# Dividing the local probabilities on VectorE instead of GpSimd in a two-layer attention kernel

### Which function is being tuned?

```python
def local_attn(x, Wqkv, Wout):                  # W = 64, H = 8, DH = 64
    q, k, v = map(towin, jnp.split(x @ Wqkv.T, 3, axis=-1))
    ke, ve = (expand(k), expand(v))             # own window and both neighbours
    sim = jnp.einsum('bhnid,bhnjd->bhnij', q, ke) * SCALE
    sim = jnp.where(valid[None, None, :, None, :], sim, -1000000000.0)
    attn = jax.nn.softmax(sim, axis=-1)
    o = jnp.einsum('bhnij,bhnjd->bhnid', attn, ve)
    ...
    return o @ Wout.T

x = _layernorm(x + _L0_attn_ref(x, ...), axis=-1)
x = _layernorm(x + _L0_ffn_ref(x, ...), axis=-1)   # light = local_attn(_ln(x, ...)), and heavy_attn
```

### What was edited?

GpSimd's two multiplications per head (128 x 768 and 128 x 128, with the reciprocals broadcast) are gone. VectorE multiplies each of a head's four blocks by its column of reciprocals, in place, one step after the reciprocal for the first head of a pair and two steps after it for the second. Each multiplication is counted, so that TensorE waits for four per head rather than two.

```diff
--- before.py
+++ after.py
@@ GpSimd @@
-                            if "prev" in has:
-
-                                for h in range(H2):
-                                    probs_h = pls[h % 4]
-                                    pool.wait_ge(s_lrec, H2 // 2 * prevs + h // 2 + 1)
-                                    wide = probs_h[:, 0:3 * 2 * P].rearrange("p (j c) -> p j c", j=3)
-                                    nc.gpsimd.tensor_tensor(wide, wide, recl[:, h, 0:3].rearrange("p (j a) -> p j a", a=1)
-                                                            .broadcast_to([P, 3, 2 * P]), ALU.mult).then_inc(s_lnorm, 1)
-                                    ends = probs_h[:, 3 * 2 * P:]
-                                    nc.gpsimd.tensor_tensor(ends, ends, recl[:, h, 3:4].broadcast_to([P, P]), ALU.mult).then_inc(s_lnorm, 1)
@@ VectorE, after the tiles of a step @@
+                                    if "prev" in has and 4 * m + k in (33, 34, 41, 42, 49, 50, 57, 58):
+
+                                        n, late = divmod(4 * m + k - 33, 8)
+                                        h = 2 * n + late
+                                        dve.wait_ge(s_lrec, H2 // 2 * prevs + n + 1)
+                                        for block_ in range(4):
+                                            piece = pls[h % 4][:, 2 * P * block_:min(2 * P * (block_ + 1), 2 * HALF)]
+                                            nc.vector.tensor_scalar(piece, piece, recl[:, h, block_:block_ + 1], None,
+                                                                    ALU.mult).then_inc(s_lnorm, 1)
@@ TensorE, transposes T @@
-                                    pe.wait_ge(s_lnorm, 2 * (H2 * prevs + h + 1))
+                                    pe.wait_ge(s_lnorm, 4 * (H2 * prevs + h + 1))
```

### Where does the old version spend its time?

How to read it: one execution, slowest core, us unless ns; L and a number is a source line. 1 busy time by engine, 2 the same in 40 slices (tenths; PEclk the granted TensorE clock), 3 DMA queues, 4 the chain that set the end, 5 groups by cost and what they waited for, 6 DMA issues and landing times. The chain is left out here.

```text
span 4626.1 us, 77021 instructions
## 1 busy us (share of the span) xinstructions
PE 4301.7 (93%) x27200; PEld 2689.2 (58%) x27200; DVE 3322.3 (72%) x6508; ACT 2417.2 (52%) x5160; POOL 1298.9 (28%) x1367
## 2 busy tenths in 40 slices
PE   4899999999999999999999999999998789999998
PEld 2355555555555555555555555555554468888887
DVE  5576777677777767677767777667777858887875
ACT  1555555555555555555555555555555434444433
POOL 1122222222222222222222222222221234344343
PEclk7899999999999999999999999999998889999998
DMA  4222222222222222222222222222110112122221
GB/s 134 86 66 65 65 65 70 68 70 68 70 66 65 65 65 66 71 74 65 65 65 70 72 70 72 70 65 65 61 44 15 36 38 80 65 65 80 65 69 60
DMA packets 192670, 307.41 MB, mean 66 GB/s; under 512 B 40420, under 2 KB 80292, under 8 KB 192294
## 3 DMA queue, kind: packets, MB, share of 16 engines
q1 hardware_dynamic: 190358, 301.95, 20.4%
q10 hardware_dynamic: 1936, 0.53, 0.1%
HBM read 182.52 MB, written 117.71 MB: 65 GB/s over the span
## 5 line engine op out<-in xcount | busy, mean ns | idle before, releaser
L837 DVE TENSOR_REDUCE nmax<-PS 128x2 f32<-128x1024 f32 x1024 | 1247.1, 1220 | 370.5 <-PE PS L1103 369.0
L722 ACT ACTIVATE probs<-PS 128x1024 f32<-128x1024 f32 x1024 | 1047.8, 1023 | 638.3 <-PE PS L1088 637.5
L676 POOL TENSOR_TENSOR pl_own<-pl_own,recl 128x768 f32<-128x768 f32 x192 | 282.7, 1472 | 1042.5 <-DVE recl L901 1042.5
L947 PE MATMUL PS<-probs,vx 128*17 128x512 f32 x4096 | 552.1, 611 | 0.0
L1088 PE MATMUL PS<-qs,ks 50*128 50x512 f32 x2048 | 517.3, 500 | 33.8 <-ACT probs L722 29.4
L1103 PE MATMUL PS<-ks,qs 48*128 48x512 f32 x2048 | 449.0, 433 | 78.9 <-DVE nmax L837 58.0
L1088 PEld LDWEIGHTS PS<-qs,ks 50*128 50x128 f32 x2048 | 195.9, 184 | 363.4 <-issue 277.3
L708 ACT ACTIVATE pl_own<-PS,nml 128x256 f32<-128x256 f32 (+1 forms) x768 | 337.4, 451 | 132.6 <-DVE nml L848 69.2
L1103 PEld LDWEIGHTS PS<-ks,qs 48*128 48x128 f32 x2048 | 199.3, 190 | 162.4 <-DVE nmax L837 108.4
L1303 ACT ACTIVATE ph<-PS,nmh 128x257 f32<-128x257 f32 x256 | 118.2, 475 | 322.4 <-DVE nmh L1335 322.4
L636 POOL TENSOR_TENSOR xn<-xn,b_o 128x1024 f32<-128x1024 f32 x32 | 75.5, 2359 | 620.9 <-DMA xn<-in_x_dram 620.9
(11 more groups left out here) (240 smaller groups left out, 9067.0 us busy)
## 6 DMA issues: line engine op xcount, KB each, us to landing
parts_d<-parts SPq DMA_DIRECT2D x256, 256.0 KB, 2.0
qs<-parts_d SPq DMA_DIRECT2D x768, 64.0 KB, 2.2
ks<-parts_d SPq DMA_DIRECT2D x768, 64.0 KB, 2.2
xT_s<-in_xT_dram SPq DMA_DIRECT2D x32, 512.0 KB, 3.8
xn<-in_x_dram SPq DMA_DIRECT2D x32, 512.0 KB, 4.0
norm_d<-xn SPq DMA_DIRECT2D x32, 512.0 KB, 2.6
light_d<-x SPq DMA_DIRECT2D x32, 512.0 KB, 3.4
probs<-norm_d SPq DMA_DIRECT2D x32, 512.0 KB, 4.8
```

Source lines behind the costliest of these rows:

```text
L676: nc.gpsimd.tensor_tensor(wide, wide, recl[:, h, 0:3].rearrange("p (j a) -> p j a", a=1) .broadcast_to([P, 3, 2 * P]), ALU.mult).then_inc( ...
L722: nc.scalar.activation(probs[:, 2 * (n % 3):2 * (n % 3) + 2, :], PS[:, 2:4, :], ACT.Exp).then_inc(s_p, 1)
L837: nc.vector.reduce_max(top[:, u // 2 % 4, u % 2, :], PS[:, into:into + 2, :], AX.X, negate=True).then_inc(s_max, 1)
L947: ins = nc.tensor.matmul(PS[32 * r:32 * r + W1, PV_BANK, :], vx[par][:, t, 4 * hg + r, :], probs[:, 2 * ((32 * curs + 2 * m + r // 2) % 3) ...
```

### How fast was the old version?

| what | of the profiled execution |
|---|---|
| its own time / its span | 4627.82 us / 4626.1 us |
| mean granted TensorE clock | 0.972 |
| TensorE busy | 4301.7 us (93%) |
| VectorE busy | 3322.3 us (72%) |
| ScalarE busy | 2417.2 us (52%) |
| GpSimd busy | 1298.9 us (28%) |
| GpSimd, division, three blocks (L676), pl_own / xn | 282.7 us, 1472 ns each / 95.4 us, 1491 ns each |
| matmuls of L1103, idle before them | 78.9 us, of it 58.0 us until the maximum L837 ended |
| weight loads of L1103, idle before them | 162.4 us, of it 108.4 us until the maximum L837 ended |
| ScalarE's exponentials L722, idle before them | 638.3 us, of it 637.5 us until TensorE's L1088 ended |

### What was predicted before the run?

TensorE and VectorE were taken as nearly full where the change acts, TensorE waiting for VectorE's maxima; 3.0 us a sequence over 30 sequences adds 90 us to 4621, giving 4711 us, range 4655 to 4790 us.

### What happened to the run time?

Slower: a run takes 2.3% more time than it did.

The change made the kernel slower: 4728.04 us, median of 4 runs (4720.51 to 4734.15), against 4623.17 us for the kernel before in the same session (4616.47 to 4627.93). The ratio is 1.0227, with a 95% interval of 1.0205 to 1.025, so about 105 us were added.

A forecast was written before the change was run, and what follows sets the result against it.

The forecast's parts named there:

- A head's four multiplications cost VectorE about 1.05 us: On VectorE: 347 ns per 256 columns, 281 ns per 128, neighbours overlapping about 70 ns; 2.1 us a period, 8.4 a sequence.
- The maximum after the first head's four comes 1.05 us late, the next one 2.1 us late, and TensorE stalls on it: On VectorE, running without a gap: maxima come 1.05 and 2.1 us late, and TensorE stalls before its next score tile.
- The delay per period: Waits followed through the periods: 1.2 us in the first, 0.8 in each of two, 0.2 last; 3.0 a sequence.
- The way to "no change": VectorE's free 1.85 to 2.1 us per period absorb nearly all 2.1; earlier probabilities help; about 4610 us; within 0.3%: chance 0.08.
- Scaling up: Whole kernel: TensorE has no later room, so 30 full sequences at 3.0 us add 90 us, 4621 to 4711 us.
- No TensorE wait was found on GpSimd's division: In the periods, 3.61 us each leaves GpSimd, which waits for the reciprocals and on which no TensorE wait was found.

### Why was the prediction right, and which of its sizes was off?

In what follows a phase is one pass of the pipeline over a sequence, and a period is the time from one reciprocal on VectorE to the next, eight steps of a phase; a phase has three full periods and one longer stretch up to the first reciprocal of the next phase.

- **The main cause.** Of the 105 us, 97.5 lie in the three periods (over 29 phases). There VectorE's new multiplications stand where VectorE has no gap, the row maximum behind them comes late, and TensorE waits for it before it writes its next score tile. With the division left out on every engine, the kernel took 4602.8 us. With the same multiplications at the same steps, but on data that nobody reads, it took 4736.8 us. With them at steps where VectorE waits for TensorE, it took 4628.5 us. So the work costs 134.0 us at these places and 25.7 us (done in 31 of 32 phases) at others; the difference, 108.3 us, is the price of the place. Idle time before the matmuls that wait for a maximum went from 78.9 to 159.4 us.
- **A head's four multiplications cost VectorE about 1.05 us: right.** It was priced from comparisons of the same form, 347 and 281 ns, less the overlap of neighbours. Measured were 348 and 282 ns, 1.07 us for four and 0.99 us from their start to the next instruction's.
- **"The maximum after the first head's four comes 1.05 us late, the next one 2.1 us late, and TensorE stalls on it": right.** Counted from the reciprocal, the two maxima of a first period start 1.00 and 1.97 us later than before. TensorE stood 0.99 us and then 0.24 us until a maximum was done; before, it did not wait for one there.
- **The delay per period: right in kind, too small in the first.** Forecast were 1.2, 0.8, 0.8 and 0.2 us, 3.0 us in all. Measured between reciprocals were 1.52, 0.86, 0.99 and, in phases at full clock, 0.2 us, 3.6 us in one phase (114.16 - 110.56). The term that was mis-sized is the first period. TensorE was 1.00 us late after the first stall, 1.39 after the second and 1.51 after a wait for a copy on VectorE, and none of it was won back by the next reciprocal. The way to "no change" that the forecast named was that VectorE's free 1.85 to 2.1 us per period take up nearly all of the new work; of the 1.9 to 2.0 us of work added per period they took up 0.5 to 1.1 us.
- **Scaling up: right.** 30 full sequences at 3.0 us gave 90 us and 4711 us. Over 29 phases 100.6 us were added, 3.5 us each; 30 of them give 104 us, and 104.9 us were measured (4728.0 against 4623.2).
- **No TensorE wait was found on GpSimd's division, and taking it off was put at nothing: right in the periods, open outside them.** With nothing in its place, the three periods kept their lengths to 0.03 us. But that kernel as a whole was 16.6 us faster than the one before, all of it outside these periods. There the length of a stretch follows the granted clock (76.9 us at full, 79.9 us where its mean was 0.96), but runs at the same mean clock of 0.975 to 0.976 still differ (4602.8 to 4608.0 us without the division, 4613.4 to 4616.9 us before). Whether the division has a part in this is not shown. The forecast held nothing for it.
- **That late probabilities hold back the transposes is another explanation of the cost, and it fell.** With transposes that wait for the reciprocals alone, the cost stayed (4736.8 us).
- **One expectation on the way failed.** Moving the four multiplications of the second head of a pair from steps 34, 42, 50 to 37, 45, 53 was to give 4685 to 4705 us and took 4745.4 us. They had stood ahead of a gap of VectorE (which shrank in their favour) and were moved to just behind it; the second and third periods grew by another 0.6 us each. The main cause stands, since the delay again runs through VectorE's order, but "later" is not the same as "into the gap".

### What carries over to other kernels?

An engine at 72% over the span can be full in the stage where work is added: read a window of that stage, and the order within it, before moving work onto it. In this kernel added work was nearly free only ahead of a gap in the engine's own order, where the engine would wait for another one; just behind the gap it delayed all that followed (4628.5 and 4745.4 us, where the kernel before took 4619.4 in the same session). To price such a move, leave the work out, run it on dead data at the same place, and run it on dead data at another: the first two times tell what the engine's time costs apart from the data's lateness, and the third tells what the place costs.

### What did the runs show of the hardware?

- GpSimd can stop a VectorE multiplication that keeps to SBUF. In the kernel that multiplies on dead data where VectorE waits for TensorE, eight multiplications at step 0 took 2.17 us and the eight at step 4 took 4.28 us, beside one addition of GpSimd; the longest single one of them took 2450 ns, where the middle one took 345. In a later phase the addition began only 0.2 us before the eight of step 4 were done, and they took 2.18 us. VectorE's timeline, GpSimd's, and the eight instructions (shortest/middle/longest ns):

```profile
2068.31 2.17 DVE L897 TENSOR_SCALAR pl_own<-b_v,recl 128x256 f32<-128x256 f32 x8
...
2078.50 4.28 DVE L897 TENSOR_SCALAR pl_own<-b_v,recl 128x256 f32<-128x256 f32 x8
```

```profile
2078.58 2.47 POOL L636 TENSOR_TENSOR xn<-xn,b_o 128x1024 f32<-128x1024 f32 x1 [79.80 <-DMA xn<-in_x_dram]
```

```profile
L897 DVE TENSOR_SCALAR pl_own<-b_v,recl x8: 275/345/2450, 2078.5 to 2082.5; 128x256 f32<-128x256 f32 x6, 128x128 f32<-128x128 f32 x2
```

- The Trainium skill, page "GPSIMD Engine Reference", section "1. Specifications", says that GpSimd shares its SBUF interfaces with VectorE, with contention where a VectorE instruction is in a two-port mode or has two SBUF inputs. These rows agree. In the changed kernel the multiplications met nothing of it: the longest on the buffer pl_own, over all phases, took 356 ns, and GpSimd is idle in the three periods.
- The granted clock explains much of the spread between phases outside the three periods, in kernels with and without the change: nine of the first 28 such stretches after the change, six before, had a mean under 1.00.
- At full clock the same stretch still took from 75.6 to 77.4 us before the change, and a short and a usual one differ in how GpSimd's work falls against VectorE's. The eight instructions of L927 (two inputs in SBUF) in a stretch of 76.90 us and in one of 75.65 us (shortest/middle/longest ns):

```profile
L927 DVE CUSTOM_DVE_ANT_0 qkl<-x,rt x8: 409/870/1522, 1985.4 to 1998.7; 128x256 f32<-128x256 f32 x8
L927 DVE CUSTOM_DVE_ANT_0 qkl<-x,rt x8: 408/414/1172, 2206.6 to 2218.6; 128x256 f32<-128x256 f32 x8
```

In the first stretch they took 7.5 us in all, and those of about 1.5 us each ran beside a GpSimd instruction of L627 or L630; in the second they took 4.4 us. That this sets the length of the stretch is not shown.
